# Layer 0's recurrence: the affine map of every chunk computed ahead of the state, with a feature-major output

## Time and profile before

| what | value |
|---|---|
| time, median of 3 runs | 1391.51 us (1371.45, 1391.51, 1394.12) |
| the profiled execution: its own time | 1381.96 us |
| its span on the slowest core (core 4) | 1380.2 us |
| spans of the eight cores | 1352.8 to 1380.2 us |
| mean granted TensorE clock of the cores | 0.908 to 0.929 |
| TensorE matmuls busy over the span | 1200.0 us (87%) |
| VectorE busy | 809.2 us (59%) |
| ScalarE busy | 738.5 us (54%) |
| GpSimd busy | 286.4 us (21%) |

### The profile page before, as it was taken

One profiled execution on the slowest core, in us unless ns is written; L12 is line 12 of the kernel. 1 busy time (PEld: TensorE's weight loads), 2 busy tenths in 40 slices (PEclk: granted clock), 3 DMA queues, 4 the chain that ended last, 5 costly groups with the idle time before them and its releaser, 6 DMA issues. The chain is left out here.

```text
span 1380.2 us, 32008 instructions; the slowest of 8 cores (1352.8 to 1380.2 us)
## 1 busy us (share of the span) xinstructions
PE 1200.0 (87%) x12293; PEld 809.9 (59%) x12293; DVE 809.2 (59%) x2088; ACT 738.5 (54%) x1474; POOL 286.4 (21%) x221
## 2 busy tenths in 40 slices
PE   6798798998898978899999999998855889889887
PEld 2696574665454735676766667676633446537563
DVE  3542244554685547778877787776256965335432
ACT  3220342112685746777876778776445867426342
POOL 1230000000000035555554555452000000020000
PEclk8895998887799999999999999999856999989987
DMA  2000009200300024535343444332069605000000
GB/s 63 13 1 0 1 1 279 67 1 1 92 1 1 1 69 114 153 79 174 94 121 116 116 137 120 94 82 64 8 159 270 176 1 166 24 0 1 1 1 3
DMA packets 53235, 98.94 MB, mean 72 GB/s; under 512 B 9555, under 2 KB 27725, under 8 KB 51773
## 3 DMA queue, kind: packets, MB, share of 16 engines
q1 hardware_dynamic: 51629, 95.25, 24.6%
q10 hardware_dynamic: 1456, 1.65, 0.5%
HBM read 73.09 MB, written 23.79 MB: 70 GB/s over the span
## 5 line engine op out<-in xcount | busy, mean ns | idle before, releaser
L1556 PE MATMUL ps<-work,prob 128*128 128x128 f32 (+1 forms) x768 | 124.5, 289 | 24.2 <-DVE turned L1528 11.3
L1556 PEld LDWEIGHTS ps<-work,prob 128*128 128x128 f32 (+1 forms) x768 | 97.9, 151 | 65.5 <-ACT prob L1596 32.1
L2314 POOL TENSOR_TENSOR rows<-rows,sined 128x1024 f32<-128x1024 f32 x48 | 113.4, 2362 | 32.9 <-DVE sined L2212 32.9
L225 ACT ACT_TABLE_LOAD x80 | 102.6, 1283 | 30.9 <-PEq L147 29.6
L1933 PE MATMUL ps<-Wqkv,shifted 128*128 128x512 f32 x192 | 101.4, 633 | 15.5 <-POOL shifted L2324 4.5
L213 PE MATMUL ps<-idle 128*128 128x512 bf16 x369 | 106.0, 421 | 8.3 <-PEq L147 8.3
L2309 POOL TENSOR_TENSOR rows<-rows,lengths 128x1024 f32<-128x1024 f32 x48 | 91.2, 1903 | 87.8 <-DVE lengths L2184 86.2
L1620 DVE TENSOR_REDUCE top<-ps 128x1 f32<-128x512 f32 (+1 forms) x128 | 72.6, 581 | 51.4 <-PE ps L1547 51.2
L1596 ACT ACTIVATE prob<-ps,top 128x154 f32<-128x154 f32 (+1 forms) x192 | 83.1, 496 | 5.8 <-DVE top L1620 5.1
L2104 ACT ACTIVATE square<-ps 128x512 f32<-128x512 f32 x96 | 57.1, 597 | 29.4 <-PE ps L1933 27.6
L1315 ACT ACTIVATE gated<-ps 128x512 f32<-128x512 f32 x36 | 21.5, 598 | 93.0 <-PE ps L1272 93.0
(11 more groups left out here) (547 smaller groups left out, 2646.2 us busy)
## 6 DMA issues: line engine op xcount, KB each, us to landing
by_window<-values_of_tokens SPq DMA_DIRECT2D x48, 512.0 KB
values_of_tokens<-values SPq DMA_DIRECT2D x24, 512.0 KB, 3.3
Wqkv<-in_L_ffn_Wqkv SPq DMA_DIRECT2D x6, 1536.0 KB, 10.5
window<-relative SPq DMA_DIRECT2D x16, 512.0 KB, 8.6
relative<-shared SPq DMA_DIRECT2D x12, 576.0 KB, 10.2
Wo<-in_L_ffn_Wo SPq DMA_DIRECT2D x6, 512.0 KB, 8.9
gate<-in_L_ffn_gate SPq DMA_DIRECT2D x9, 256.0 KB, 8.0
up<-in_L_ffn_up SPq DMA_DIRECT2D x9, 256.0 KB, 8.0
```

Source lines behind the costliest of these rows:

```text
L225: self.nc.scalar.activation(self.spare[:, self.tables - 1:self.tables], self.const["cols"][:, 0:1], func)
L1556: mm = nc.tensor.transpose(turned_at(i)[:, g, k, :], prob[:, i % PR, g, a:a + m], core.const["ident"])
L2314: nc.gpsimd.tensor_tensor(a, a, sined[:, kind, :], ALU.add).then_inc(added, 1)
```

```diff
-    late = core.consts(mem, "restart128", "pick2", "supper", "upper", "levels") \
-        + [(rows[:, i, :], io["L0_attn_ln_" + n].unsqueeze(0).broadcast_to([P, P])) for i, n in enumerate("wb")]
+    late = core.consts(mem, "restart128", "pick2", "supper", "upper", "levels", "centre64") \
+        + [(gain[:, i:i + 1], io["L0_attn_ln_" + n].unsqueeze(1)) for i, n in enumerate("wb")]
...
             @block.tensor
             def _(pe):
+                for i, a in enumerate((keff, beta, alpha)):
+                    for t in range(TILES):
+                        mm = nc.tensor.transpose(tok(core.bank(i), t), tok(a, t), core.const["ident"])
+                    mm.then_inc(turned, 1)
+                for t in range(TILES):
+                    mm = nc.tensor.matmul(tok(core.bank(3), t), tok(v, t), core.const["centre64"][:], start=True, stop=True)
+                mm.then_inc(turned, 1)
+                nc.tensor.matmul(core.bank(4), W["g2"][:], mid[:, 3, :], start=True, stop=True).then_inc(spread_done, 1)
+                nc.tensor.matmul(core.bank(5), hd[:], rkr, start=True, stop=True).then_inc(spread_done, 1)
...
+                for h in range(2):
+                    for c in range(TILES):
+                        u = unit(c, h)
+                        mm = nc.tensor.matmul(core.bank(0)[:, D64 * u:D64 * u + D64], akT[:, u, :], v_tok[:, c, hp(h)], start=True, stop=True)
+                mm.then_inc(w_done, 1)
+                for c in range(2):
+                    for h in range(2):
+                        nc.tensor.matmul(y_at(c, h), v_tok[:, c, hp(h)], rkT[:, unit(c, h), :], start=(c == 0), stop=False)
...
+                for s in range(GROUPS):
+                    pe.wait_ge(added, adds(steps - GROUPS + s))
+                    for j in range(TWO):
+                        mm = nc.tensor.matmul(core.bank(s)[:, P * j:P * j + P], two(Y_, s)[:, j, :], two(X_, s)[:, j, :], start=True, stop=True)
+                    mm.then_inc(chunk_done, 1)
...
+                def passing_on(c):
+                    for h in range(2):
+                        nc.tensor.matmul(passing(c, h), core.const["ident"][hp(h), hp(h)], core.const["ident"][hp(h), hp(h)], start=True, stop=False)
+                        mm = nc.tensor.matmul(passing(c, h), through(c, h), b_tok[:, c, hp(h)], start=False, stop=True)
+                    return mm
+
+                def carried(c):
+                    for h in range(2):
+                        mm = nc.tensor.matmul(new(c, h), passed[hp(h), c - 1, :], state[hp(h), c, :], start=False, stop=True)
+                    mm.then_inc(new_done, 1)
...
+                own_part(0)
+                own_part(1)
+                pe.wait_ge(chunk_copied, 3)
+                corrected(0).then_inc(new_done, 1)
+                passing_on(1)
+                pe.wait_ge(chunk_copied, 4)
+                passing_on(2).then_inc(passing_done, 1)
+                for c in range(1, TILES):
+                    for h in range(2):
+                        mm = nc.tensor.matmul(reading(c, h), through(c, h), rbT[:, unit(c, h), :], start=True, stop=True)
+                mm.then_inc(reading_done, 1)
+                corrected(1)
+                pe.wait_ge(passing_copied, 1)
+                pe.wait_ge(state_ready, 1)
+                carried(1)
+                y_corrected(0)
+                y_corrected(1)
+                pe.wait_ge(reading_copied, 1)
+                read(1).then_inc(y_done, 1)
+                own_part(2)
+                corrected(2)
+                pe.wait_ge(state_ready, 2)
+                carried(2)
+                for c in range(2, TILES):
+                    for h in range(2):
+                        nc.tensor.matmul(y_at(c, h), v_tok[:, c, hp(h)], rkT[:, unit(c, h), :], start=(c == 2), stop=False)
+                y_corrected(2)
+                y_corrected(3)
+                read(2)
+                pe.wait_ge(state_ready, 3)
+                read(3).then_inc(y_done, 1)
+                variance(0)
+                spread(0)
+                variance(1)
+                core.fill(5, 2)
+                spread(1)
+                core.fill(5, 3)
...
             @block.scalar
             def _(act):
+                nc.scalar.activation(bonus[:], bonus[:], ACT.Identity, bias=gain[:, 1:2]).then_inc(bonus_shifted, 1)
+                core.bring_table(ACT.Sqrt)
+                act.wait_ge(w_done, 1)
+                nc.scalar.copy(X_[:, :, 0:D64], core.bank(0).rearrange("p (u d) -> p u d", u=G)).then_inc(w_copied, 1)
...
+                for i in range(2):
+                    act.wait_ge(y_done, i + 1)
+                    nc.scalar.activation(half(sq2, i), y_half(i), ACT.Square).then_inc(y_squared, 1)
+                    act.wait_ge(var_done, i + 1)
+                    nc.scalar.activation(norm[:, 2 * i:2 * i + 2, :], core.bank(var_bank[i])[:, 0:4].rearrange("p (t h) -> p t h", h=2), ACT.Sqrt,
+                                         bias=core.const["cols"][:, 1:2], scale=1.0 / D64).then_inc(rooted, 1)
...
+                next_state(0)
+                dve.wait_ge(reading_done, 1)
+                nc.vector.tensor_tensor(reads[:, P:N], core.bank(1)[:, 0:N - P], rt[:, P:N], ALU.add).then_inc(reading_copied, 1)
+                next_state(1)
+                next_state(2)
+                scale_y(0)
+                invert(0)
+                dve.wait_ge(scaled_done, 1)
+                dve.wait_ge(shift_gated, 1)
+                scale_y(1)
+                finish(0)
+                invert(1)
+                dve.wait_ge(scaled_done, 2)
+                finish(1)
-        turn_tokens(core, xr, y, Centring(core, mem, W["Wo"]))
         normalise(core, x, [(core.const["centre"], x), (W["Wo"], xr)], XBLOCKS)
```

More of the change, by code:

```diff
@@ L694, in l0_attn @@
         sb = lambda shape, name="work": core.buffer(mem, shape, name)
-        mix, vec, W, down, up, rows, late = core.weights("l0a", mem, l0_attn_weights)
+        mix, vec, W, down, up, gain, late = core.weights("l0a", mem, l0_attn_weights)
         core.need("l0a", "early")
@@ L802, in _ @@
                     nc.scalar.activation(a[:], a[:], ACT.Exp).then_inc(act_step, 1)
[L804 to L811, removed]
+        k_tok, b_tok = sb([P, TILES, P]), sb([P, TILES, P])
         G = 2 * TILES
         GR = G // 4
-        U_, M_, Y_, T_ = (sb([P, G, P]) for _ in range(4))
+        U_, M_, Y_, T_, X_ = (sb([P, G, P]) for _ in range(5))
         akT, rbT, rkT = (sb([P, G, P]) for _ in range(3))
-        at = lambda a, u: a[D64 * (u // TILES):D64 * (u // TILES) + D64, P * (u % TILES):P * (u % TILES) + P]
+        gate, gain_gate, bonus, turned_rt = xa, xw, xv, xg
         four = lambda a, g: a[:, 4 * g:4 * g + 4, :]
@@ L824, in l0_attn, with _ @@
         padded = sb([P, 2, 2, N], "padded")
-        with core.stage("cross_done", "cross_masked", "padded") as (block, cross_done, cross_masked, pads):
+        with core.stage("padded", "turned", "spread_done", "turned_by_dve", "turned_by_act", "gates_out", "bonus_out", "cross_done", "cross_masked") as \
+                (block, pads, turned, spread_done, turned_by_dve, turned_by_act, gates_out, bonus_out, cross_done, cross_masked):
+            @block.tensor
+            def _(pe):
+                for i, a in enumerate((keff, beta, alpha)):
[7 more added lines that the diff above has]
+                nc.tensor.matmul(core.bank(5), hd[:], rkr, start=True, stop=True).then_inc(spread_done, 1)
+                for i in range(4 * GR):
+                    side, right = pairs[i // GR][0:2]
+                    pe.wait_ge(pads, 2 * side + i % GR + 1)
+                    bank = (i + 6) % 8
+                    if bank in (0, 1):
+                        pe.wait_ge(turned_by_dve, bank + 1)
+                    elif bank in (2, 3):
+                        pe.wait_ge(turned_by_act, bank - 1)
+                    elif bank == 4:
+                        pe.wait_ge(gates_out, 2)
+                    elif bank == 5:
+                        pe.wait_ge(bonus_out, 1)
+                    for j in range(4):
+                        u = 4 * (i % GR) + j
+                        mm = nc.tensor.matmul(core.bank(bank)[:, P * j:P * j + P], tok(padded[:, side, u // TILES, :], u % TILES), tok(right, u % TILES), start=True, stop=True)
+                    mm.then_inc(cross_done, 1)
             @block.scalar
@@ L831, in _ @@
                         nc.scalar.activation(padded[:, side, h, :], a, ACT.Copy, scale=core.const["pick2"][:, h:h + 1]).then_inc(pads, 1)
[L833 to L843, removed]
+                act.wait_ge(turned, 3)
+                nc.scalar.copy(X_[:, :, D64:P].rearrange("p (h c) d -> p h c d", h=2), core.bank(2).rearrange("p (c h d) -> p h c d", c=TILES, h=2)) \
+                    .then_inc(turned_by_act, 1)
+                act.wait_ge(turned, 4)
+                nc.scalar.copy(v_tok[:], bank4(3)).then_inc(turned_by_act, 1)
+                act.wait_ge(spread_done, 1)
```

(56 more changed lines are left out.)

89 lines of the change are left out of this document (49 added, 40 removed).

## The result

The kernel after took 1329.74 us (median of 4 runs, 1326.41 to 1331.67). Against 4 runs of the kernel before (median 1381.48 us, 1368.46 to 1394.12) it took 0.9703 of the time, with a 95% interval of 0.9670 to 0.9735: faster by 3.0%, about 41 us. The ratio leaves out disturbed executions of the kernel before, which is why the plain median stands higher than it suggests.

What follows compares the result with a forecast made beforehand. The prediction took the first layer's dependent chain, walked by every core, as the bound: front 3.4 and tail 26.6 make 30, less 2 for a low clock, 28 net against 1371 to 1394, giving 1358 us, range 1338 to 1373.

Steps and rivals of the forecast that it cites:

- it all comes off the end: First layer's chain of dependent stages, walked by every core itself: whatever is taken off it shortens the kernel, 28 us net.
- The front: Last VectorE product (42.34) to last mask (57.48): merging the products and turning stages ends it at about 54.0, removing 3.4 us.
- the 2.8 put down: Front, ahead of the cross products: TensorE's 16 turns and eight more products' worth would take about 2.8 us.
- The price of 0.116 us: Front: price per TensorE product, from 7.41 us over 64, used for the turns and added products.
- The inverse: Stage behind the front: doubling steps stay as they are; the new products before it fit into TensorE's wait for VectorE.
- The tail: Last addition (96.98) to next layer norm's first product (140.56): 43.6 us replaced by 17, removing 26.6 us.
- the 5.5 laid behind TensorE's work: Tail: some 5.5 us for copies, squares, root, inverse and finish, added to 11.5 us of small matmuls.
- The 0.206 us: Tail: price of each of about 56 small matmuls, the recurrence's mean at granted clock 0.53, together 11.5 us.
- The low clock behind the tail: Next stages: 2 us taken off the saving because 18 idle products behind the recurrence are gone.
- The way to end slower: Low clock outlives the tail, doubling the next 41.6 us: costs 40 against 30 saved, 1401 us; slower by over 2%: 0.03.

## Why the prediction was right in its direction and too small

The prediction said: faster, because the change acts on a chain of stages that nothing else hides; 3.4 us from merging the front stages, nothing from the inverse, 26.6 from the tail (from the inverse's last addition to the next layer norm's first product), 2 given back to a low clock, 28 in all, 1358 us in a range of 1338 to 1373. Measured were 1329.74 us, below that range, and a ratio of 0.9703 (0.9670 to 0.9735), 41 us. So the direction and the place of the gain were right, and its size was not: the number is off by 28 us, 13 of them the saving and the rest the time before, 1386 in the forecast (1358 and 28) and 1370 by the ratio (1329.74 over 0.9703). Point by point:

- That it all comes off the end: it did. The median core reached the layer norm behind the recurrence at 104.9 us in place of 138.6, and the kernel's time fell by more than these 33.7 us.
- The front: 3.4 us were forecast, 1.9 to 2.2 came on most cores. TensorE's new products ahead of the cross products took 3.95 us (43.60 to 47.55) not the 2.8 put down. The price of 0.116 us was the mean of one record, and each of these f32 products stands as two: the 12 turns, one record each, did take 0.11 us, but the four products that centre v took 0.22 each and the two of 512 columns 0.86 each.
- The inverse: the prediction left it as it was, but it went from 38.2 to 39.5 down to 36.4 us. In the old kernel TensorE waits for VectorE at the start of this stage, and the first doubling steps ran at half clock (0.50 from 61.1 to 67.9 us). The change puts real products in that wait. With idle products put there in the old kernel, the stage took 36.8 us at full clock.
- The tail: this is the step that failed in size. The prediction took 43.6 us down to 17: 56 products at 0.206 us each, the mean of the old walk at a clock of 0.53, are 11.5, and 5.5 were added for copies, squares, root, inverse and finish. It took 13.0 us, at a clock of 1.00. The term that was too large is the 5.5 laid behind TensorE's work: that work ran beside it, and TensorE was busy for 11.71 of the 13.03 us, 1.4 of them idle products. The other term came out near by luck, as two errors cancelled. The 0.206 us is the mean of a record (20.63 us over 100), and a product of the old walk stands as two, so it cost 0.41 us there; and the new tail's 60 products (120 records) ran at full clock, most of them with the other head's beside them. Priced right for the low clock that was assumed, the tail would have come to about 28.6 us (56 times 0.413, and 5.5), an estimate. What the prediction did not see is that the old price was that of an order and of a clock, which need not go along.
- The low clock behind the tail: 2 us were taken off, 2.6 us were given back between this layer norm and the one behind the cross-attention (60.9 to 63.5 us).
- The way to end slower (the low clock outliving the tail and doubling the next 41.6 us): it did not come. The clock behind the tail was 0.80 over 35 us on the slowest core, not 0.5, and 2.6 us were lost there, not 40.

The main cause of the measured gain is that the walk over the chunks fell from 32.3 to 8.0 us, and the larger part of that needs no new algebra: it comes with the order of TensorE's products and with the clock. In the old walk products on 128 partitions and on 64 took turns, and the clock stood at 0.5 for 31 to 34 us. With nothing changed in the old kernel but the order, so that both heads' products of one height stand together, a chunk fell from 8.06 to 3.46 us and the walk to 15.2 us (96.21 to 111.44) on a core where the clock stayed up nearly to the walk's end, which it did on six of eight; that is 17 of the 24 us. The whole kernel then took 0.9875 of its time (0.9759 to 0.9990), so the gain of the reordering alone is between almost nothing and 33 us.

Of the 4.6 us of a chunk, the order itself is 2.0 at the low clock and the clock 2.6 (a chunk in the new order on a core at the low clock took 6.07). Taken the other way round, the clock is about 3.4 and the order 1.2: with idle products in the old walk a chunk at full clock took 5.94 us, about 1.3 of it the idle products (an estimate). With the turns kept and only the accumulation spread over other places the chunk stayed at 8.06 us. What the order does is two things, fewer turns and the two heads' products on 64 partitions side by side; their shares are estimated from the traces (of the 1.1 us that a chunk's six output products gain at the low clock, about 0.76 and 0.37), not shown by a run.

The other 7 us of the walk are the feature-major output, the akT products computed ahead and the maps, of which the maps' own work is about 1.6 (estimated from the new kernel with the old serial walk, tail 17.96 us at full clock with idle products in it). The 5.9 us behind the walk are the finish in halves inside the stage, in place of a row of 512-wide VectorE operations and a turning stage; no run takes these apart.

The Trainium skill bears on this: TensorEngine Tiling (Array Packing), section Key Properties, says "Mode switching requires drain", that is, changing how the array is divided empties it first. The trace agrees: at full clock the six output products took 2.04 us taking turns and 1.31 us grouped, though part of that is the two heads side by side. The lower clock level of 1.2 GHz, which the array leaves with activity, stands in the Trainium skill, TensorE: Matmul & The Clock Gate, section Part 1: The HAM clock gate. Here the old walk stayed at it while TensorE counted as busy for 20.63 of 20.70 us, so a full busy row was no sign of a full clock.

What stays open: 33.7 less 2.6 us, 31 in all, are placed in the first 170 to 200 us. By the ratio the slowest core's time fell by about 41. The rest lies spread over later parts whose instructions are the same, in differences of up to 3 us per part and in both directions; the longest part took 491.6 us before and 488.8 after (medians of the cores), but also 491.8 in the new kernel with the old serial walk, so this may be the spread between executions, and no run here settles it. Nor is it shown why the clock holds in one walk and not in another. The order is not all of it: in the new kernel with a serial walk, its products grouped too, the clock fell on all eight cores during the walk, between 94 and 100 us. The reverse, the new kernel with its products taking turns again, was not tried.

## What to carry to other kernels

Before rewriting the algebra of a chain of small products, look at the operands' heights in the timeline: where products on 64 and on 128 partitions take turns, group them by height across heads, which costs a few moved lines and also sets the two heads' small products side by side. Price new small products by rows of the same shape at the same clock, not by the mean of a stretch that runs at half clock, and count whether a row's number is of products or of records: an f32 product here is two. Do not add other engines' work behind TensorE's when it can run beside it. Look at the clock of every core: idle products held it in the old walk on five of eight, made the other three tails longer, and the kernel gained nothing. In the wait ahead of the inverse they held it on all eight (36.8 us), as real work did on seven (36.4).

## What the runs showed of the hardware

- The order of products of different height costs at either clock: the output's six products at full clock took 2.04 us taking turns (101.59 to 103.63, old walk with idle products) and 1.31 us grouped (98.98 to 100.29), and a whole chunk at the low clock took 8.06 us against 6.07.
- Two heads' products on 64 partitions that stand together take no longer than one alone; in the single records of the trace they start 0.007 us apart. From the old walk with idle products, at full clock, a lone one (x2) and a pair (x4), then a pair at the low clock from the grouped walk (a lone one took the same 0.69 in the kernel before):

```profile
101.95 0.43 PE L975 MATMUL ps<-state,work 64*128 64x64 f32 x2
...
103.63 0.44 PE L953 MATMUL ps<-state,work 64*128 64x64 f32 x4
...
103.16 0.69 PE L976 MATMUL ps<-state,work 64*128 64x64 f32 x4
```

- A change of the operand's width alone costs as well: in the grouped walk at full clock the records of two 128*128 products start 0.11 us apart, and from the last of them to the first record of a 128*64 product pass 0.21 (98.51 to 98.72).
- The kernel after still has such turns: the eight products that make the passing-on matrices (identity on 64 partitions, then one on 128) start 0.26 us apart at full clock, about 2 us for the eight, while the four products of one shape that open the tail, the heads in pairs, take 0.29 us together (93.25 to 93.54). The timeline of the kernel after:

```profile
93.25 0.45 PE L956 MATMUL ps<-work 128*64 128x64 f32 x8
...
93.75 0.33 PE L965 MATMUL ps<-work 64*64 64x64 f32 x2
...
94.01 0.33 PE L966 MATMUL ps<-work 128*64 128x64 f32 x2
...
94.26 0.19 PEld L965 LDWEIGHTS ps<-work 64*64 64x64 f32 x2
```

- The busy share did not tell the clock: over the walk TensorE counted as busy for 31.64 of 32.40 us before, at a clock of 0.52, and for 14.53 of 15.23 us with the products grouped, at 0.96.
